# Running a kernel's narrow F32R matmuls at their own 128 columns instead of widening them to 256

### What does this kernel compute?

```python
q = jnp.einsum('bte,fe->btf', x, Wq).reshape(b, t, H, D).transpose(0, 2, 1, 3)   # H = 16, D = 64, t = 1024
...
attn = jnp.einsum('bhtd,bhsd->bhts', q, k) * scale
...
attn = jnp.where(causal[None, None], -jnp.inf, attn)
attn = jax.nn.softmax(attn, axis=-1)
out = jnp.einsum('bhts,bhsd->bhtd', attn, v).transpose(0, 2, 1, 3).reshape(b, t, H * D)
return jnp.einsum('btf,ef->bte', out, Wo)
```

### What was edited?

Two widenings go away. A score piece of 128 columns is multiplied as 128, and so is the last value chunk of each group, which then reads only the second half of its buffers. Nothing else is changed; the buffers and their zeros stay.

```diff
@@ scores_of
                 for c in range(0, width, CH):
-                    cols = slice(c, c + max(2 * P, min(CH, width - c)))
+                    cols = slice(c, c + min(CH, width - c))
                     pe.matmul(scores[n % 2][:, cols], q, K_hi[j][h][:, cols], start=True, stop=False)
                     last = pe.matmul(scores[n % 2][:, cols], q, K_lo[j][h][:, cols], start=False, stop=True)
@@ pv
                 hi, lo, cols, out = chunk_buffers(m)
-                if hi is last_hi:
-                    cols, out = slice(0, 2 * P), slice(2 * P, CH)
                 v = V[pair][:, j, h].rearrange("p c d -> p (c d)")
                 pe.matmul(outs[:, out], v, hi[:, cols], start=(j == 0), stop=False)
                 pe.matmul(outs[:, out], v, lo[:, cols], start=False,
                           stop=(j == 4 * (G % 2) + 3)).then_inc(s_pv, 1)
```

### What did one profiled run look like?

How to read it: one execution, slowest core, us unless ns; L and a number is a source line. 1 busy time by engine, 2 the same in 40 slices (tenths; PEclk the granted TensorE clock), 3 DMA queues, 4 the chain that set the end, 5 groups by cost and what they waited for, 6 DMA issues and landing times. The chain is left out here.

```text
span 2379.1 us, 40695 instructions
## 1 busy us (share of the span) xinstructions
PE 1960.6 (82%) x10738; PEld 1609.2 (68%) x10739; DVE 1494.2 (63%) x3450; ACT 1232.4 (52%) x2773; POOL 659.1 (28%) x765
## 2 busy tenths in 40 slices
PE   7787685469899889999889989889989870999991
PEld 4465473358778777778777778778778640888881
DVE  5566676347778877777877777877778753122212
ACT  2533422147667666667666667667667630233330
POOL 1112222223332332332332332332332315000005
PEclk9797897589999999999999999999999985999996
DMA  8000000042422422422422432432422205333225
GB/s 274 0 0 0 0 0 0 24 98 50 98 71 45 99 71 47 99 71 45 98 72 47 95 71 48 95 72 49 98 71 45 45 4 189 102 104 114 87 85 153
DMA packets 87254, 168.42 MB, mean 71 GB/s; under 512 B 18839, under 2 KB 62648, under 8 KB 85688
## 3 DMA queue, kind: packets, MB, share of 16 engines
q1 hardware_dynamic: 72648, 152.83, 24.9%
q0 software_dynamic: 3072, 8.39, 1.1%
q10 hardware_dynamic: 11376, 5.41, 0.9%
HBM read 134.21 MB, written 21.89 MB: 66 GB/s over the span
## 5 line engine op out<-in xcount | busy, mean ns | idle before, releaser
L898 POOL TENSOR_SCALAR probs<-probs,recip 128x128 f32<-128x128 f32 (+7 forms) x512 | 383.7, 751 | 930.8 <-DVE recip L1128 930.2
L1036 ACT ACTIVATE probs<-scores,low 128x128 f32<-128x128 f32 (+7 forms) x512 | 381.7, 746 | 138.5 <-DVE low L1123 78.1
L1123 DVE CUSTOM_DVE_ANT_0 scores<-scores,near 128x128 f32<-128x128 f32 (+7 forms) x512 | 390.2, 762 | 12.9 <-PE scores L951 6.1
L1044 ACT CAST pt_hi<-turned 128x512 fp32r<-128x512 f32 (+2 forms) x640 | 333.3, 521 | 120.1 <-PE turned L961 109.9
L1133 DVE TENSOR_TENSOR pt_lo<-turned,pt_hi 128x512 fp32r<-128x512 f32 (+2 forms) x640 | 385.2, 607 | 12.4 <-ACT pt_hi L1044 9.5
L961 PE MATMUL turned<-ident,probs 128*128 128x128 f32 x2304 | 383.3, 275 | 7.3 <-DVE pt_lo L1133 6.8
L980 PE MATMUL outs<-pt_hi,v 128*128 128x512 f32 (+2 forms) x640 | 283.6, 443 | 84.1 <-DVE o_t L1139 55.5
L961 PEld LDWEIGHTS turned<-ident,probs 128*128 128x128 f32 x2304 | 285.0, 141 | 60.3 <-DVE pt_lo L1133 18.7
L950 PE MATMUL scores<-k_hi,q 128*128 128x512 f32 (+2 forms) x768 | 285.4, 372 | 23.5 <-issue 14.7
L951 PE MATMUL scores<-k_lo,q 128*128 128x512 f32 (+2 forms) x768 | 264.9, 353 | 0.0
L981 PE MATMUL outs<-pt_lo,v 128*128 128x512 f32 (+2 forms) x640 | 235.8, 368 | 0.0
(11 more groups left out here) (223 smaller groups left out, 3556.5 us busy)
## 6 DMA issues: line engine op xcount, KB each, us to landing
weights<-in_w_moe SPq DMA_DIRECT2D x41, 2048.0 KB
k_hi<-k_hi SPq DMA_DIRECT2D x96, 256.0 KB, 2.9
k_lo<-k_lo SPq DMA_DIRECT2D x96, 256.0 KB, 4.3
w_raw<-in_w_qkv SPq DMA_DIRECT2D x16, 768.0 KB, 4.5
near<-bias_rows SPq DMA_DIRECT2D x64, 128.0 KB, 2.1
q_swap<-q SPq DMA_DIRECT2D x32, 256.0 KB, 4.9
q<-q SPq DMA_DIRECT2D x32, 256.0 KB, 4.2
q<-q_swap SPq DMA_DIRECT2D x32, 256.0 KB, 3.0
```

The source lines that it names most:

```text
L898: nc.gpsimd.tensor_scalar(rows[:], rows[:], recip[:, n:n + 1], 1.0, ALU.mult, ALU.mult).then_inc(s_nm, 1)
L1036: nc.scalar.activation(probs[g][r][:], scores[n % 2][:, 0:width], ACT.Exp, bias=low[:, n:n + 1], scale=-1.0, accum_out=total[:, n:n + 1]). ...
L1044: nc.scalar.copy(hi[:, cols], turned[m % 2][:, out]).then_inc(s_th, 1)
L1123: nc.vector.tensor_tensor_reduce(cols, cols, near[n // NB][:, SEQ - width:], 1.0, 3.0e38, ALU.add, ALU.min, low[:, n:n + 1]).then_inc(s_lo ...
```

### What were the times without the change?

| | |
|---|---|
| time, median of 3 runs | 2384.96 us (2381.73 to 2387.63) |
| the profiled execution, span | 2379.1 us |
| mean granted TensorE clock | 0.915 of full speed |
| attention, first score matmul to last value matmul | about 490 to 1915 us |
| TensorE busy in those 1425 us | 1289.32 us |
| VectorE, ScalarE, GpSimd busy there | 1084.12, 967.63, 485.07 us |
| granted clock there | 0.97 |

### What was predicted before the run?

TensorE was taken to bound the attention, busy 1289 of 1425 us. Plain F32 pricing of 512 narrow matmuls added 56 us, three quarters of it, 43 us, reaching the end: 2428 us, range 2390 to 2446.

### Faster or slower?

Change in run time: +0.43%.

With the narrow matmuls the kernel took 2392.34 us (median of 11 runs, 2385.85 to 2398.12) against 2382.17 us before (median of 11): a ratio of 1.0043, 95% interval 1.0031 to 1.0055. It is 10 us slower, where 43 us had been forecast.

The account below looks back on a forecast made before the run.

Parts of the forecast that it names:

- The price of a narrow matmul: Attention's 512 narrowed score and value matmuls: 128-column F32R falls back to plain F32 price, 0.11 us more each, 56 us.
- three quarters: Share of the 56 us of extra TensorE time expected to reach the kernel's end, 43 us; idle time absorbs the rest.
- the other case: Same 512 matmuls stay single pass at a transposition's 0.09 us: 0.03 us less each, 15 us won, 2370 us.
- Slower: Whole kernel: slower by over 0.3%, chance 0.81; within 0.3% 0.06; faster by over 0.3% 0.13.

### Why was the prediction right and wrong?

**The price of a narrow matmul: wrong, and it was the main term.** The prediction held it likely that 128 columns of F32R fall back to the price of plain F32, 0.23 us a call: 0.11 us more for each of 512 matmuls, 56 us in all, of which it took three quarters (42 us; it wrote 43). They stay a single pass, with one record per call: the two parts of a narrow pair take 0.16 to 0.17 us together where a pair of 256 columns took 0.24. Taking one kind of matmul's price for another's, with no row of the kind itself, was the step that failed. The rows at hand gave no sign that F32R needs wide matmuls: 256 columns already cost half of what 512 cost, 0.12 against 0.23 us.

**The gain of the other case: the single matmul about right, the sum too large.** The other case was a single pass no shorter than a transposition of 128 columns, 0.09 us, and 15 us won whole. Measured were 0.08 to 0.09 us on average over a pair, 17 us over the 256 pairs. But the matmul or transposition right behind a narrow pair is followed 0.02 to 0.05 us later than before, a term that the sum did not have, and with it about 8 us are left (an estimate from the medians of both traces at full clock).

**Slower: right by luck, for a reason that the prediction did not have.** The main cause of the 10 us is TensorE's granted clock, which the prediction's sum put at no change. Its mean over all runs fell from 0.914 to 0.906. In the profiled attention the time at half clock rose from 91 to 146 us, worth at most 27 us, which ate what the narrow matmuls saved and 13 us more. That 2392 us lies just inside the forecast range, 2390 to 2446, is the same luck. That the clock carries the loss is shown from three sides. Over 69 runs of the kernel before, 0.001 less of mean clock goes with 1.3 us more, which makes 10 us of the 0.0078 that the change lost. Then, 256 spare matmuls in TensorE's idle places raised the changed kernel's clock from 0.906 to 0.916 and made it 5 us faster though they only add work. And a stall of 0.28 us in each of the 16 turns, with no change to TensorE's work, brought its clock back to 0.914 and its time to 2382.66 us, that of before; of those last 10 us, and of that rise of the clock, about half and over a third come once, ahead of the attention.

**Why the clock falls more often: open, with one theory that fits in part.** Of the two halves of the change, narrow scores alone lost 11 us and narrow value chunks alone lost nothing. Narrowing only the first score row of each head, which stands where TensorE often waits, cost 4 us; narrowing only the fifth cost nothing; both together cost 11 us. So thinner work in that one place does not account for the loss, and stall alone gave part of the clock back. Around one such first row TensorE was busy 4.68 us of 6 after the change and 4.74 before, and the clock halved in one and not in the other; this single place does not tell whether the small difference or the moment decided. What fits is that the matmuls save a little in every turn, and the same idle places then fall at other moments against the clock's changes. The Trainium skill, page "TensorE: Matmul & The Clock Gate", section "What's actually happening", says that the window over which the hardware watches TensorE runs freely and does not start with the kernel; the stretches compared here do not contradict that, though no trace shows the window itself. Which length of a turn is a good one stays open: the same stall made the kernel before 5 us slower, where a change of its mean clock by 0.003 had been expected and 0.001 was measured, and a longer stall left the changed kernel at 2389.73 us.

**What the matmuls are worth apart from the clock.** With the same stall in both kernels their time at half clock was about equal, 117 and 113 us, and the narrow matmuls then made the kernel 4.6 us faster (2382.66 against 2387.27 us). With the spare matmuls in both, the two took 2387.47 and 2385.45 us, which is no measurable difference, at clocks of 0.916 and 0.921. The sign of this change hangs on the timing around it.

### What carries over to other kernels?

Where TensorE sets the time and also waits at fixed places of a loop, read the granted clock of the loop before and after a change, not only the busy time: a saving of 1% of a stage can be smaller than what the clock gives or takes. The spread of one kernel's own runs tells what the clock is worth, here 1.3 us for 0.001 of it. To judge such a change by itself, compare it with the clock held alike, for instance with the same small stall or the same spare work in both kernels. The price of a matmul that the trace does not hold should be measured, or its other case given real weight, before a sum is built on it. And a shorter matmul is judged together with the one behind it: here half of what a pair saved was lost there.

### What was not expected of the hardware?

- F32R at 128 columns runs in one pass: the first of a pair was followed after 0.05 to 0.06 us, the second after 0.11 us. What stands behind the pair was then followed later than behind a pair of 256 columns: a score matmul of 512 columns after 0.28 us instead of 0.23, a transposition after 0.13 instead of 0.11.
- Adding work or stall made a kernel faster: 256 spare matmuls of 512 columns by 5 us, and 0.28 us of stall a turn by 10 us, 5 of them ahead of the turns.
- Halving the columns of 512 matmuls made TensorE's busy time longer: 1297.50 us against 1286.76 us in the attention, since more of it ran at half clock.
